# An expert loop in which VectorE's index copies move behind the gate product and three register loads move elsewhere

**Profiler page.** The page is one execution under the profiler, slowest core; times in us unless marked ns, Lnnn a source line. Parts: engine busy times, 40 slices in busy tenths (PEclk is TensorE's granted clock), DMA queues, the critical chain, the costliest instruction groups (busy, mean ns, idle before and its releaser), DMA issues.

```text
span 893.8 us, 15585 instructions
## 1 busy us (share of the span) xinstructions
PE 771.1 (86%) x3592; PEld 574.3 (64%) x3594; DVE 575.4 (64%) x1154; ACT 383.1 (43%) x641; POOL 298.2 (33%) x234
## 2 busy tenths in 40 slices
PE   3799999989886589988899998999999999999900
PEld 1687888868763234374677776777777777777700
DVE  3755463257776834675767776767786777767448
ACT  3432332121243341102456665666675666655300
POOL 1000000003745300001256554556555555556400
PEclk9899999999998699989999999999999999999965
DMA  9706300050112401100288899788897988876588
GB/s 342 273 1 256 98 0 1 1 212 1 48 48 85 162 24 50 45 36 25 85 190 235 228 243 303 181 217 227 227 252 173 259 237 241 226 193 115 89 260 325
DMA packets 55115, 138.88 MB, mean 155 GB/s; under 512 B 7536, under 2 KB 7664, under 8 KB 54576
## 3 DMA queue, kind: packets, MB, share of 16 engines
q1 hardware_dynamic: 37088, 94.99, 30.0%
q0 software_dynamic: 18000, 43.54, 24.6%
HBM read 99.72 MB, written 38.80 MB: 155 GB/s over the span
## 4 chain that ended last, share of the span: by engine, by line
PE 63%; DVE 13%; DMA 10%; issue 5%; ACT 3%; POOL 3%; DVEq 2%; ACTq 0%; SPq 0%; POOLq 0%
PE ps L753 14%; PE ps L755 14%; PE ps L754 14%; PE ps L768 7%; DMA work<-h_rows,stage 6%; PE ps L931 3%; PE ps L896 3%; PE ps L997 2%; PE ps L780 2%; PE ps L748 2%; DMA expert_sums<-scratch,stage 2%; DMA w_big<-in_wmod_dram 1%; DVE w_qh L1494 1%; DVE work L1359 1%; DVE xs L1495 1%
## 5 line engine op out<-in xcount | busy, mean ns | idle before, releaser
L495 POOL DMA_INDIRECT expert_sums<-scratch,stage x80 | 155.1, 1938 | 137.7 <-ACT scratch L705 127.7
L753 PE MATMUL ps<-hi_ring,xgT_hi 128*128 x320 | 133.9, 419 | 6.0 <-DVE w_big L1410 4.1
L475 POOL DMA_INDIRECT work<-h_rows,stage x81 | 81.3, 1003 | 142.4 <-DVE stage L1373 73.0
L755 PE MATMUL ps<-hi_ring,xgT_lo 128*128 x320 | 126.6, 396 | 0.0
L754 PE MATMUL ps<-w_big,xgT_hi 128*128 x320 | 125.9, 394 | 0.0
L1410 DVE TENSOR_TENSOR w_big<-w_big,hi_ring (+1 forms) x64 | 112.2, 1758 | 4.8 <-issue 4.8
L665 ACT ACTIVATE hi_ring<-w_big (+1 forms) x64 | 94.7, 1488 | 25.2 <-issue 25.2
L435 POOL TENSOR_TENSOR xs<-xs,scratch 128x512 f32<-128x512 f32 x12 | 15.7, 1312 | 198.4 <-DVEq L1262 198.4
L753 PEld LDWEIGHTS ps<-hi_ring,xgT_hi 128*128 128x128 f32 x320 | 60.7, 190 | 19.1 <-issue 8.9
L755 PEld LDWEIGHTS ps<-hi_ring,xgT_lo 128*128 128x128 f32 x320 | 60.5, 189 | 13.6
L753 PE MATMUL ps<-hi_ring,actT_hi 128*128 x160 | 64.8, 405 | 3.2 <-DVE actT_lo L1456 2.8
(11 more groups left out here) (221 smaller groups left out, 1491.3 us busy)
## 6 DMA issues: line engine op xcount, KB each, us to landing
w_big<-in_gate_dram SPq DMA_DIRECT2D x32, 512.0 KB, 5.1
w_big<-in_up_dram SPq DMA_DIRECT2D x32, 512.0 KB, 6.7
w_big<-in_down_dram SPq DMA_DIRECT2D x32, 512.0 KB, 6.0
expert_sums<-scratch SPq DMA_DIRECT2D x1, 4352.0 KB, 17.2
xs<-in_x_dram SPq DMA_DIRECT2D x4, 1024.0 KB, 10.4
h_rows<-work SPq DMA_DIRECT2D x4, 1024.0 KB, 4.2
expert_sums<-scratch SPq DMA_DIRECT2D x16, 256.0 KB, 2.0
w_qh<-expert_sums SPq DMA_DIRECT2D x8, 512.0 KB, 9.8
```

What stands on the lines that cost most here:

```text
L475: pool.indirect_dma_start(out=xg[:, par, :], out_offset=None, in_=h2_dram, in_offset=bass.IndirectOffsetOnAxis(ap=stage[:, par, 0:1], axis ...
L495: pool.indirect_dma_start(out=acc_dram[par], out_offset=bass.IndirectOffsetOnAxis(ap=stage[:, par, 1:2], axis=0), in_=ye[:, par, :], in_of ...
L753: pe.matmul(out, hi, w_hi, start=first, stop=False)
L755: return pe.matmul(out, lo, w_hi, start=False, stop=last)
```

**Timings so far.**

| what | value |
|---|---|
| time, median of 3 runs | 894.82 us (893.9 to 900.21) |
| profiled execution, and its span | 895.59 us, 893.8 us |
| busy, whole span: TensorE, VectorE, ScalarE, GpSimd | 86%, 64%, 43%, 33% |
| granted TensorE clock from 600 to 800 us | 1.00 |
| DMA engines' busy share from 600 to 800 us | 0.85 to 0.90 |
| products in the loop (lines 753 to 755), spacing in the chain that ended last | 0.23 us |
| transposes of x in that chain (line 931, four) | 0.44 us |

**Computes.**

```python
def _clamped_swiglu(x, wg, wu, wd):
    g = jnp.clip(x @ wg.T, -ALPHA, ALPHA)
    u = jnp.clip(x @ wu.T, -ALPHA, ALPHA)
    return jax.nn.silu(g) * u @ wd.T
...
scores = jnp.sqrt(jax.nn.softplus(flat @ router_w.T))
_, idx = jax.lax.top_k(scores + expert_bias, K)
topv = jnp.take_along_axis(scores, idx, axis=1)
topv = topv / (topv.sum(axis=-1, keepdims=True) + 1e-20)
probs = jnp.zeros((T, E), flat.dtype).at[jnp.arange(T)[:, None], idx].set(topv)
...
out = sum over e of probs[:, e, None] * _clamped_swiglu(flat, gate_w[e], up_w[e], down_w[e])
out = out + _clamped_swiglu(flat, shared_gate_w, shared_up_w, shared_down_w)
```

**Modification.** On VectorE `take_p(t + 1)` goes from ahead of the low part of x to behind the gate product, and the register that holds its expert number is loaded between clip and gate product, as is the register of the `If`. On ScalarE the register of the `If` is loaded at the end of the step before. In the hardware loops of both engines the register of the expert begun in the step before is carried over in a register, where it was loaded again at the head of each pair.

```diff
@@ -711,12 +711,11 @@
             def split_at(t):
                 return sc.value_load(etab[0:1, 1, bass.ds(t, 1)], min_val=0, max_val=NE - 1)
 
-            def step(t, i, par, start, before):
+            def step(t, i, par, start, before, e):
 
                 if start >= 1:
                     act_high(t - 1, 1 - par, first=(start < 3))
                 x_high(t + 1, 1 - par, first=(start == 0))
-                e = split_at(t)
                 for begun, part_ in ((before, 1), (e, 0)):
                     if begun is not None:
                         with sc.If(begun != 0):
@@ -725,15 +724,20 @@
                 silu(t, par)
                 if start >= 1:
                     evac_y(t - 1, i - 1 + par, (t - 1) & 3, 1 - par, first=(start < 3))
-                return e
-
-            begun = None
+                return split_at(t + 1)
+
+            begun, e = None, split_at(0)
             for t in range(4):
-                begun = step(t, t // 2, t % 2, t, begun)
-            with sc.Fori(2, pairs) as i:
-                begun = split_at(i * 2 - 1)
-                for par in range(2):
-                    begun = step(i * 2 + par, i, par, 4, begun)
+                begun, e = e, step(t, t // 2, t % 2, t, begun, e)
+            with sc.register("begun_split") as begun_reg, sc.register("split_now") as now_reg:
+                sc.reg_mov(begun_reg, begun)
+                sc.reg_mov(now_reg, e)
+                with sc.Fori(2, pairs) as i:
+                    begun, e = (sc.snap(reg, min_val=0, max_val=NE - 1) for reg in (begun_reg, now_reg))
+                    for par in range(2):
+                        begun, e = e, step(i * 2 + par, i, par, 4, begun, e)
+                    sc.reg_mov(begun_reg, begun)
+                    sc.reg_mov(now_reg, e)
             act_high(pairs * 2 - 1, 1)
             evac_y(pairs * 2 - 1, pairs - 1, (pairs * 2 - 1) & 3, 1)
 
@@ -1392,8 +1396,10 @@
                 ve.tensor_scalar(tend_i[:, NE:NE + 1], tend_i[:, NE:NE + 1], -2, None, ALU.add).then_inc(tables_ready, 1)
                 ve.sem_inc(route_over, 1)
 
-            def take_p(t, par):
-                e = ve.value_load(etab[0:1, 0, bass.ds(t, 1)], min_val=0, max_val=NE - 1)
+            def expert_of(t):
+                return ve.value_load(etab[0:1, 0, bass.ds(t, 1)], min_val=0, max_val=NE - 1)
+
+            def take_p(t, par, e):
                 ve.wait_ge(xt_done, t + 1)
                 ve.tensor_copy(pcol[:, bass.ds(t & 3, 1)], xg[:, par, bass.ds(e + D, 1)])
                 ve.tensor_copy(stage[:, par, 0:1], tab[:, bass.ds(t + 2, 1), 0]).then_inc(staged_in, 1)
@@ -1427,7 +1433,7 @@
                     slot_table()
                 if kind == "first":
                     ve.wait_ge(tables_ready, 1)
-                    take_p(0, 0)
+                    take_p(0, 0, expert_of(0))
                     x_low(0, 0)
                     for n in range(len(SPLIT)):
                         split_lo(0, 0, n)
@@ -1461,11 +1467,11 @@
 
                 if start >= 1:
                     act_low(t - 1, 1 - par)
-                take_p(t + 1, 1 - par)
                 x_low(t + 1, 1 - par)
-                e = split_at(t)
                 clip(t, par, first=(start < 2))
+                e, following = split_at(t), expert_of(t + 1)
                 gated(t, par)
+                take_p(t + 1, 1 - par, following)
 
                 for begun, part_ in ((before, 1), (e, 0)):
                     if begun is not None:
@@ -1479,10 +1485,13 @@
             begun = None
             for t in range(4):
                 begun = step(t, t % 2, t, begun)
-            with ve.Fori(2, pairs) as i:
-                begun = split_at(i * 2 - 1)
-                for par in range(2):
-                    begun = step(i * 2 + par, par, 2, begun)
+            with ve.register("begun_split") as begun_reg:
+                ve.reg_mov(begun_reg, begun)
+                with ve.Fori(2, pairs) as i:
+                    begun = ve.snap(begun_reg, min_val=0, max_val=NE - 1)
+                    for par in range(2):
+                        begun = step(i * 2 + par, par, 2, begun)
+                    ve.reg_mov(begun_reg, begun)
             act_low(pairs * 2 - 1, 1)
 
 
```

**Effect.** Slower: a run takes 3.4% more time than it did.

The changed kernel took 926.43 us (median of 4 runs, 923.09 to 932.35) against 895.97 us before (4 runs): ratio 1.0341, 95% interval 1.0273 to 1.0409. It is 30 us slower. The profiled execution took 927.98 us, its span was 926.2 us, and its mean granted TensorE clock was 0.952 against 0.953 before, so the clock is not the difference.

What follows compares the result with a forecast made beforehand. TensorE was taken to set the pace most of the time, some 4.8 us of a 5.2 us tile, with VectorE close behind. 894.8 us less 12 for VectorE plus 4 for the gather gave about 887 us, range 875 to 902.

Steps and rivals of the forecast that it cites:

- 12 us gained by VectorE: Expert loop: about 12 us left of VectorE's 22.9 us gap after TensorE's floor and tiles held by the gather or ScalarE.
- 4 us charged for the later gather: Loop of two tiles: the gather starts near 609 us instead of 606.72, behind the gate product; charged 4 us.
- VectorE's gap of 22.9 us: In front of VectorE's first index copy: 22.9 us idle in 45 cases, read as the register load for its address.
- the clip can start some 0.6 us earlier: On VectorE: moving the load and two copies of 0.15 us from ahead of the clip starts it 0.6 us earlier.
- Part of the gather's 6.2 us should be queueing: Gather's median landing time, 6.2 us: part is queueing behind the scatter issued just ahead, which a later start would shorten.
- The way to the other side: Landing time stays, two-tile loop 0.4 us longer, 65 tiles lose 0.2 us each: 908 us; slower by over 1%, chance 0.21.

**Why the prediction was wrong.**

Forecast were 887 us and a range of 875 to 902; the time rose from 896.0 to 926.4 us. **The main cause is the gather of x.** Its row numbers are written by the stage copy, which the change put behind the gate product. The gather then starts later, and just where VectorE splits weights with an instruction that reads two SBUF operands. Under that split GpSimd's gather stands still until the split is over and takes 2.1 us in place of 0.99. Start, landing, transposes, clip, gate product and stage copy close a loop of two tiles, and this loop became the longest: gathers went from 5.20 to 5.69 us apart, and TensorE's transposes waited 27.3 us for them in place of 4.4. With the two copies back in their old place and all register loads left moved, the kernel took 893.15 us. With the order of before and the gather (and with it the scatter queued behind it on GpSimd) held until the gate product, it took 915.07.

The forecast was a sum, 12 us gained by VectorE and 4 us charged for the later gather. Both terms failed, the second by far: the moved loads gained 2 us, and the later copies cost about 33 (926.43 against 893.15).

Point by point:

- *VectorE's gap of 22.9 us comes off, which leaves about 12 us in the time.* This step failed. The gap in front of the first index copy did go to zero, but the idle time in front of the gate product rose from 34.0 to 51.1 us and that in front of the split from 4.4 to 18.4. The silu leaves VectorE 0.48 us of waiting between clip and gate product, and the two loads often took longer than that: the gap became 0.77 us in the median, and 1.43 in one tile on the path that ended last. The loads alone were worth 2 us in place of 12.
- *The copies are still paid, later, and the clip can start some 0.6 us earlier.* The copies were as long as before. What counted was the place of the one that writes the row numbers: it releases the gather, and the gather had started 1.1 us ahead of the start of a gate product, in the median, and now starts 1.4 us behind it.
- *Part of the gather's 6.2 us should be queueing, which a later start would shorten; 4 us charged for the loop.* A later gather did land sooner: without the stretch the landing time was 4.0 us in the changed order against 6.1 in the old one, and TensorE waited 2.7 us against 2.0. That fits queueing, which no run tested by itself. The charge of 4 us is the step that failed most. With the order of before, holding the gather, and with it the scatter behind it, cost 20 us. The charge left out the length of the gather on GpSimd: with the split the landing time only fell to 5.4 us. With a one-input maximum of the same length in place of the split (1753 ns against 1758; the low parts of those weights are left out) the changed kernel took 898.63 us, 27.8 less. In the old order, where the split meets scatters, that exchange gave 10.5, so about 17 us of the loss are there because the split now meets gathers.
- *The way to the other side: every gather closes a loop of two tiles that is longer than now, 908 us.* This loop was the right mechanism, held for the less likely case and with too small a size. It reckoned 0.4 us for two tiles, 0.2 a tile. Its own figures, a landing at 615.2 us where the transposes were due at 614.4, give 0.8 us for two tiles: 0.4 a tile and 26 us. Measured were 0.49 us a tile. That these figures come so near is in part luck, as the landing time did not stay but fell, and the stretch of 1.1 us and the register loads ahead of the gate product, which the forecast did not have, lie in that loop too.

The row that warned stood in the trace before: scatters took 1.56 to 2.38 us, with a median of 2.19 us where they met a split and 1.59 us where not, while every gather, none of which started under one, took 0.98 to 0.99. The Trainium skill, page "SBUF — State Buffer", section "Who interferes with whom", says that a VectorE instruction with two SBUF inputs contends with a GpSimd instruction that reads SBUF, since its second input comes through the read interface that both share. The runs agree: 2.1 us under the two-input split, 0.985 us under the one-input maximum of the same length, and 0.99 us under the clip, which writes to SBUF but reads PSUM.

What stays open: some 14 us of the 30 remain when the stretch is gone (898.63 against 884.93 us), almost without waits for the gather.

**What to carry to other kernels.**

A tiny copy can be the start of a long chain: before moving one, follow its semaphore to what it releases, and add up the loop that closes over the buffers, with the lateness in it. Look also at what will run beside the released work: here a GpSimd gather that met a two-input VectorE instruction took 2.1 us in place of 0.99. And a wait hides register loads only as far as it is long; add up the sequencer's rows before putting two loads into a wait of half a microsecond, which here became 0.77 us.

**What the runs showed of the hardware.**

- GpSimd's gather took 0.98 to 0.99 us alone and 2.08 to 2.28 us when it started under a VectorE instruction of 1.76 us with two SBUF inputs. All 52 such gathers ended 0.85 to 0.87 us behind the end of that instruction. Under one of 1.75 us with a single SBUF input the gather stayed at 0.985 us. Scatters took 2.19 us in the median where they met the two-input instruction and 1.59 us beside the one-input one.
- A register load of VectorE from the table took 0.30 to 0.31 us in the median in both kernels, at most 0.32 us for the one that feeds the index copy before, and up to 0.99 us in its new place. Why some loads are slow there was not tried.
- With nothing to stretch it, a gather that started 2.1 us behind the end of the scatter before it (median) took 4.0 us from its start to its landing; one that started 0.8 us behind it took 6.1 us. Whether that distance is the reason was not tried.
